# A step table and a first projection of eight weight matrices, put into one stretch of code

## The diff under test

One function, `steps_and_first_table`, takes the place of `raw_edges`, `make_steps`, `layer0`, `project` and `side_by_side`, as one block of code. ScalarE issues the loads of x's first four blocks and of the weights, SP those of the edges and then the rest of x. TensorE turns x straight from `cur`, two blocks ahead; ScalarE takes all four tiles. VectorE makes the step table in the same order of operations as before; the one matmul of its count stands ahead of block 4 of the projection, its seven sets of turnings ahead of blocks 14 to 20. The block of zeros is no longer projected (NP is 49 x 128). `agg` is allocated after the stretch.

```diff
-NP = NBA * P
+NP = NB * P
+COUNT_AT, TURNS_AT, ROWS_AFTER, WHOLE_AFTER = 4, 14, 15, 24
...
+    def steps_and_first_table():
...
+        groups = (0, 4, 12, NB)
...
+        def load_x(eng, q):
+
+            lo, hi = groups[q], min(groups[q + 1], NB - 1)
+            eng.dma_start(cur[:, lo:hi, :], x[lo * P:hi * P, :].rearrange("(b p) d -> p b d", p=P)).then_inc(x_in[q], 16)
...
+                pool.wait_ge(tiles_ready, 1)
+                pool.wait_ge(tiles_stored, 16)
+                for k in range(SC):
+                    nc.gpsimd.indirect_dma_start(
+                        out=f[:, k, :, :].rearrange("p f e -> p (f e)"), out_offset=None, in_=tiles_dram,
+                        in_offset=bass.IndirectOffsetOnAxis(ap=til_i[:, k:k + 1], axis=0)).then_inc(gth, 16)
+
+            @block.sync
+            def _(sp):
+                sp.wait_ge(cleared, 1)
...
+                load_x(sp, 1)
+                sp.wait_ge(fields_made, 3)
+                sp.dma_start(tiles_dram.rearrange("(c p) w -> p c w", p=P),
+                             f[:].rearrange("p c f e -> p c (f e)")).then_inc(tiles_stored, 16)
+                load_x(sp, 2)
+                sp.wait_ge(constants, 1)
+                sp.dma_start(cur[0:LAST, NB - 1, :], x[(NB - 1) * P:N, :]).then_inc(x_in[2], 16)
+                for i in range(NB):
+                    sp.wait_ge(taken, 4 * i + 4)
+                    sp.dma_start(t0[i * P:(i + 1) * P, :, :], ob[:, i % 4].rearrange("p (r d) -> p r d", r=R)).then_inc(stored[i % 4], 16)
+                    if i == ROWS_AFTER:
+                        sp.wait_ge(masked, 1)
+                        sp.dma_start(dloc_dram.rearrange("(c p) e -> p c e", p=P), d16[:]).then_inc(rows_out, 16)
...
+                    if i == WHOLE_AFTER:
+                        sp.wait_ge(packed, 1)
+                        sp.dma_start(whole_dram.rearrange("(o q) e -> o q e", o=1), wrow[:]).then_inc(whole_out, 16)
...
             @block.vector
             def _(dve):
...
+                nc.vector.tensor_reduce(cnt[:, NB:2 * NB], cmp_lo[:], op=ALU.add, axis=AX.X).then_inc(counted, 1)
+                dve.wait_ge(summed, 1)
+                ch.link(nc.vector.tensor_copy(cnt[:], ps[6][:, 0:2 * NB]))
...
+                nc.vector.tensor_scalar(whole[:], whole[:], -BIG, None, ALU.mult).then_inc(masked, 1)
+
+                for k in range(SC):
+                    col = slice(k * P, (k + 1) * P)
+                    dve.wait_ge(turned_in, k + 1)
+                    nc.vector.tensor_copy(dloc[:, col], ps[6][:, 0:P])
...
+            @block.scalar
+            def _(act):
+                load_x(act, 0)
+                for r in range(R):
+                    act.dma_start(w0[:, :, r * D:(r + 1) * D], w_view(w_rel[r])).then_inc(w_in[r // 2], 16)
+
+                def copy_xt(i):
+                    act.wait_ge(x_turned, i + 1)
+                    nc.scalar.copy(xt[:, i % 2].rearrange("p h e -> p (h e)"), ps[4 + i % 2][:, 0:2 * P]).then_inc(xt_ready, 1)
+                copy_xt(0)
+                for i in range(NB):
+                    for n in range(4):
+                        act.wait_ge(mm_done, 4 * i + n + 1)
+                        if n == 0 and i >= 4:
+                            act.wait_ge(stored[i % 4], 16 * (i // 4))
+                        nc.scalar.copy(ob[:, i % 4, n * 512:(n + 1) * 512], ps[n][:, 0:512]).then_inc(taken, 1)
+                        if n == 0 and i + 1 < NB:
+                            copy_xt(i + 1)
 
             @block.tensor
             def _(pe):
...
+                def turn_x(i):
+                    for q in range(3):
+                        if i == groups[q]:
+                            pe.wait_ge(x_in[q], 32 if q == 2 else 16)
+                    if i >= 2:
+                        pe.wait_ge(xt_ready, i - 1)
+                    to = ps[4 + i % 2]
+                    nc.tensor.transpose(to[:, 0:P], cur[:, i, 0:P], ident[:])
+                    nc.tensor.transpose(to[:, P:2 * P], cur[:, i, P:D], ident[:]).then_inc(x_turned, 1)
+
+                def count_steps():
+                    pe.wait_ge(counted, 1)
+                    nc.tensor.matmul(ps[6][:, 0:2 * NB], ones[:], cnt[:], start=True, stop=True).then_inc(summed, 1)
+
+                def turn_steps(k):
...
+                        pe.wait_ge(copied, k)
+                    else:
+                        pe.wait_ge(masked, 1)
...
+                for i in range(NB):
+                    if i == COUNT_AT:
+                        count_steps()
+                    elif 0 <= i - TURNS_AT < SC:
+                        turn_steps(i - TURNS_AT)
+                    pe.wait_ge(xt_ready, i + 1)
+                    for n in range(4):
+                        if i == 0:
+                            pe.wait_ge(w_in[n], 32)
+                        else:
+                            pe.wait_ge(taken, 4 * (i - 1) + n + 1)
+                        for h in range(2):
+                            mm = nc.tensor.matmul(ps[n][:, 0:512], xt[:, i % 2, h, :], w0[:, h, n * 512:(n + 1) * 512],
+                                                  start=h == 0, stop=h == 1)
+                        mm.then_inc(mm_done, 1)
+                    if i + 2 < NB:
+                        turn_x(i + 2)
```

More of the change, by code:

```diff
@@ L111, in build @@
     cur = sb("cur", [P, NBA, D], FP)
-    agg = sb("agg", [P, NBA, W4], FP)
     rows_src = sb("rows_src", [P, SP_], I32)
@@ L138, in build @@
     x2_dram = nc.dram_tensor("x2_dram", (NBA * P, D), FP, kind="Internal").ap()
-    def raw_edges(c):
-        f = sb("fields", [P, SC, NF, P], FP, c)
[L144 to L150, removed]
+    def steps_and_first_table():
+        c = ExitStack()
+        w0 = sb("w0", [P, 2, R * D], FP, c)
+        ob = sb("ob0", [P, 4, R * D], FP, c)
+        xt = sb("xt0", [P, 2, 2, P], FP, c)
+        f = sb("fields", [P, SC, NF, P], FP, c)
+        dst_i, prev_i, next_i, src_i, typ_i = (sb(f"{q}_i", [P, SC, P], I32, c) for q in ("dst", "prev", "next", "src", "typ"))
+        thr, first, num, zero, cum, cum0, shift, ids, key, rank = (sb(q, [P, NB], FP, c) for q in (
+            "thr", "first", "num", "zero", "cum", "cum0", "shift", "ids", "key", "rank"))
+        cnt = sb("cnt", [P, 2 * NB], FP, c)
+        step, blk, til, blk128, id_of = (sb(q, [P, SC], FP, c) for q in ("step", "blk", "til", "blk128", "id_of"))
+        til_i = sb("til_i", [P, SC], I32, c)
+        ind = sb("ind", [P, SC, NB], FP, c)
+        ind0 = sb("ind0", [P, SC, NB], FP, c)
+        brow = sb("brow", [1, SP_], FP, c)
+        crow = sb("crow", [1, SP_], FP, c)
+        wrow = sb("wrow", [1, 2, SP_], FP, c)
+        ordered = sb("ordered", [P, NBA], FP, c)
+        place_f = sb("place_f", [1, NBA, 2], FP, c)
+        cmp_lo = sb("cmp_lo", [P, NB, CH], FP, c)
+        cmp_hi = sb("cmp_hi", [P, NB, CH], FP, c)
+        less = sb("less", [P, NB, NB], FP, c)
+        at_rank = sb("at_rank", [P, NB, NB], FP, c)
+        d16 = sb("d16", [P, SC, P], BF, c)
+        as_rows = lambda a: a[:].rearrange("p a b -> p (a b)")[:, 0:SC * P].rearrange("p (c e) -> p c e", e=P)
+        ok, mrow = as_rows(at_rank), as_rows(less)
+        marks16 = sb("marks16", [P, SC, 2, P], BF, c)
+        whole = sb("whole", [P, 2, SC], FP, c)
+        (cleared, constants, made, numbered, edges_in, fields_made, tiles_stored, counted, summed, tiles_ready, masked, rows_out,
+         turned_in, copied, packed, whole_out) = (sem(f"{q}_s") for q in (
+             "cleared", "constants", "made", "numbered", "edges_in", "fields_made", "tiles_stored", "counted", "summed",
+             "tiles_ready", "masked", "rows_out", "turned_in", "copied", "packed", "whole_out"))
+        x_turned, xt_ready, mm_done, taken = (sem(f"{q}_l0") for q in ("x_turned", "xt", "mm", "taken"))
+        groups = (0, 4, 12, NB)
+        x_in = [sem(f"x_in_l0{q}") for q in range(3)]
+        w_in = [sem(f"w_in_l0{n}") for n in range(4)]
+        stored = [sem(f"stored_l0{u}") for u in range(4)]
+        gth = tiles_gathered
@@ L162, in _ @@
                 nc.gpsimd.memset(src_i[:, full, :], 0)
-                nc.gpsimd.memset(typ_i[:, full, :], 0)
+                nc.gpsimd.memset(typ_i[:, full, :], 0).then_inc(cleared, 1)
                 nc.gpsimd.memset(ident[:], 0.0)
+                nc.gpsimd.memset(cur[:, NB - 1:NBA, :], 0.0)
                 nc.gpsimd.memset(ones[:], 1.0)
-                nc.gpsimd.memset(eps[:], LN_EPS).then_inc(m, 1)
-                pool.wait_ge(m, 1)
+                nc.gpsimd.memset(eps[:], LN_EPS).then_inc(constants, 1)
+                pool.wait_ge(constants, 1)
                 nc.gpsimd.affine_select(out=ident[:], in_=ident[:], compare_op=ALU.not_equal, fill=1.0,
@@ L172, in _ @@
                 nc.gpsimd.iota(iota_p[:], [[0, 1]], base=0, channel_multiplier=1,
[L173 to L258, removed]
@@ L259, in _ @@
+                               allow_small_or_imprecise_dtypes=True).then_inc(made, 1)
```

(315 more changed lines are left out.)

47 lines of the change are left out of this document (4 added, 43 removed).

## The computation

```python
hx = jnp.einsum('ni,rio->rno', x, weight)          # first projection: table0, 8 relations
msg = hx[edge_type, src]
agg = jax.ops.segment_sum(msg, dst, num_segments=num_nodes)
...
x = _layernorm(x + _L0_gnn_ref(edge_index, x, edge_type_8, ...), axis=-1)
x = _layernorm(x + _L1_gnn_ref(x, edge_index, ...), axis=-1)
x = _layernorm(x + _L2_gnn_ref(x, src, dst, ...), axis=-1)     # three attention sums
x = _layernorm(x + _L3_gnn_ref(x, W, edge_index), axis=-1)
```

## The kernel as it stood

| what | before |
|---|---|
| time, median of 3 runs | 7165.9 us (7163.7 to 7167.95) |
| the profiled execution: its time / its span | 7165.8 / 7164.0 us |
| busy share PE / DVE / ACT / POOL | 71% / 59% / 41% / 67% |
| granted clock of TensorE, mean | 0.764 |
| DMA, mean | 124 GB/s |

### Its profile

One profiled execution on the slowest core, in us unless ns is written; L12 is line 12 of the kernel. 1 busy time (PEld: TensorE's weight loads), 2 busy tenths in 40 slices (PEclk: granted clock), 3 DMA queues, 4 the chain that ended last, 5 costly groups with the idle time before them and its releaser, 6 DMA issues. The chain is left out here.

```text
span 7164.0 us, 102635 instructions
## 1 busy us (share of the span) xinstructions
PE 5070.0 (71%) x16844; PEld 2940.8 (41%) x16844; DVE 4236.9 (59%) x11715; ACT 2926.1 (41%) x11762; POOL 4805.5 (67%) x5023
## 2 busy tenths in 40 slices
PE   2987767767777765777775777775677777677766
PEld 1444444443333333444443444443344444333333
DVE  3115555554444456777775777776677777544444
ACT  0320000000000016888885788886788888000000
POOL 0007777767777754777775777775777776677776
PEclk9997788777777777777776777777677777666676
DMA  3444444433333334555553455544444444333333
GB/s 107 147 149 117 117 118 118 118 104 106 106 106 106 106 86 149 141 141 141 141 141 94 138 141 140 141 140 134 131 140 140 136 140 112 103 112 112 111 112 105
DMA packets 480754, 885.79 MB, mean 124 GB/s; under 512 B 162459, under 2 KB 299205, under 8 KB 480262
## 3 DMA queue, kind: packets, MB, share of 16 engines
q0 software_dynamic: 240176, 662.04, 33.1%
q1 hardware_dynamic: 195440, 175.18, 8.0%
q10 hardware_dynamic: 44646, 43.24, 1.9%
HBM read 775.32 MB, written 102.18 MB: 122 GB/s over the span
## 5 line engine op out<-in xcount | busy, mean ns | idle before, releaser
L442 POOL DMA_INDIRECT rows_a<-table,stage_a x4992 | 4795.5, 961 | 1810.6 <-issue 1026.1
L567 PE MATMUL ps<-rows_a,hot_a 128*128 128x256 f32 (+1 forms) x4992 | 2108.3, 535 | 849.3 <-DMA rows_a<-table,stage_a 582.8
L1851 ACT ACTIVATE rows_a<-rows_a,ex_a 128x64 f32<-128x64 f32 x9984 | 2415.8, 337 | 0.0
L1911 PE MATMUL ps<-rows_a,hot_a 128*128 128x260 f32 x4992 | 1936.7, 512 | 157.9 <-DVE agg L1769 139.1
L530 DVE TENSOR_TENSOR agg<-agg,ps 128x256 f32 (+1 forms) x2496 | 1047.5, 420 | 1479.3 <-PE ps L567 1458.4
L567 PEld LDWEIGHTS ps<-rows_a,hot_a 128*128 128x128 f32 x4992 | 1070.9, 251 | 1799.3 <-DVE agg L530 899.7
L1769 DVE TENSOR_TENSOR agg<-agg,ps 128x260 f32 x2496 | 1038.0, 416 | 340.5 <-PE ps L1911 189.7
L1911 PEld LDWEIGHTS ps<-rows_a,hot_a 128*128 128x128 f32 x4992 | 1043.3, 240 | 451.2 <-issue 321.3
L1995 ACT ACTIVATE root_a<-mv_a,eps 128x1 f32<-128x1 f32 x49 | 14.4, 295 | 1039.1 <-DVE mv_a L2018 1039.1
L514 DVE TENSOR_TENSOR hot_a<-ps,dloc 128x1024 f32<-128x1024 f32 x312 | 379.1, 1217 | 0.0
L1668 DVE TENSOR_TENSOR hot_a<-ps,dloc 128x1024 f32<-128x1024 f32 x312 | 378.5, 1213 | 0.0
(11 more groups left out here) (281 smaller groups left out, 3988.1 us busy)
## 6 DMA issues: line engine op xcount, KB each, us to landing
rows_a<-table,stage_a POOLq DMA_INDIRECT x4992, 2.8
dstt_a<-dloc_dram SPq DMA_DIRECT2D x156, 512.0 KB
table<-ob SPq DMA_DIRECT2D x50, 1024.0 KB, 4.4
table<-ob_n SPq DMA_DIRECT2D x98, 130.0 KB
x_dram<-cur ACTq DMA_DIRECT2D x1, 6400.0 KB
cur<-x_dram ACTq DMA_DIRECT2D x1, 6400.0 KB, 30.4
table<-obg SPq DMA_DIRECT2D x49, 130.0 KB, 2.0
table<-ob_a ACTq DMA_DIRECT2D x49, 128.0 KB
```

The source lines that it names most:

```text
L442: nc.gpsimd.indirect_dma_start(out=rows[:, j, 0:width], out_offset=None, in_=table, in_offset=bass.IndirectOffsetOnAxis(ap=stage[:, j:j + ...
L567: nc.tensor.matmul(ps[n % banks][:, 0:width], hot[:, m % nbuf, j, :], rows[:, n % RING, :], start=True, stop=True).then_inc(step_done, 1)
L1851: ins = nc.scalar.mul(a, a, ex[:, k % GV, s, h:h + 1])
L1911: nc.tensor.matmul(ps[j % banks][:, 0:W4], hot[:, j, :], rows[:, k % GV * UG + j, :], start=True, stop=True).then_inc(step_done, 1)
```

## On the chip

The kernel now needs 1.9% less time.

The kernel took 7026.06 us (median of 8 runs, 7024.17 to 7031.47) beside 7163.09 us for the kernel before (8 runs): ratio 0.9808, 95% interval 0.9798 to 0.9819, 137 us less. The profiled execution's span is 7026.6 us.

What follows compares the result with a forecast made beforehand. TensorE's projection was taken to bound the changed stretch, the gathers what follows. Start 14 + TensorE 357 + stall 4 + end 6.5 = 381 us against 520.8, 139 us saved: 7027 us, range 7012 to 7045.

Steps and rivals of the forecast that it cites:

- the count: In the projection, ahead of block 4: the step table's count adds 0.75 us to TensorE's work.
- the whole saving: Ahead of the next stage: laying the table under the projection gives 381 us against 520.8, so 139 us saved.
- TensorE bounds the stretch: In the projection: TensorE is always busy at clock 1.00, 49 blocks of 7.03 us, 344 us.
- The table does not hold TensorE up: Beside the projection: VectorE needs 59 us from the count's copy, done by 105 us; block 14 starts near 116.
- ScalarE can take all four tiles of a block: In the projection: ScalarE's four tiles take 2.7 us of each 7 us.
- 14 us for the start: Start of the program: 14 us for block 0 of x and first weights, counting the wait for the later weights.
- Seven turnings of 1.7 us, 12 us: On TensorE among the projection's blocks: the table's seven turnings add about 1.7 us each, 12 us.
- A stall of 4 us: Early projection: first stores queue behind the large load of x with four output buffers free; 4 us, an estimate.
- 6.5 us for the end of the stage: Between the projection and the next stage: the end costs 6.5 us again.
- What follows starts and runs as before: After the projection: what follows is bound by the gathers and starts as before.
- The way named to the slower side: Uninterrupted stretch at clock 0.66: 357 us become 541, 184 us more, 7211 us in all; chance of slower 0.02.

## Looking back

### Why the prediction was right

The prediction said 7027 us (7012 to 7045); the kernel took 7026.06 us. The main cause of the 137 us is that the step table no longer stands ahead of the projection but beside it. TensorE has two parts in the table, one product that counts and seven sets of turnings. With these put back ahead of the projection's first block, and nothing else undone, the kernel was only 54.6 us faster than before, and GpSimd's first work for the next stage stood at 466.1 us in place of 381.3.

What the 139.5 us are made of, by which that first work of the next stage moved (520.8 to 381.3):

- 84.8 us are the overlap as built (466.1 - 381.3).
- 24.7 us are the order of the loads: before, the first instruction of the table waited until ScalarE had issued all of x and the weights, and the edges' loads started at 24.98 us. The kernel before with this order alone changed reached the next stage at 496.1 us in place of 520.8.
- 7.1 us are the block of zeros that is no longer projected, read as one block's length, not tried by itself.
- The rest, about 23 us, is read from the traces only. Before, VectorE stood 8.75 us ahead of the count, at the edge between two stages, while the tiles were stored; TensorE stood 9.4 us between VectorE's last operation on the table (to 118.5) and the first turning (127.9), while results of the table were stored; and 7.1 us went between the last turning (151.9) and the first product (158.9). With table and projection in one stretch but one behind the other these three are close to nothing, and the wait for the gathered tiles is 3 us shorter (13.9 to 10.9); against them stands that the edges arrive some 5 us later, beside x and the weights.

The prediction's words give the whole saving to the overlap. Its sum counts from the start of the program and takes 49 blocks, so it holds the other three parts without naming them; the number was right for more reasons than the one it gave.

Point by point:

- *TensorE bounds the stretch, 7.03 us a block, 344 us for 49 blocks, at full clock.* Right in kind: outside the wait named below, 50.00 us busy of every 50, granted clock 1.00. Measured 7.09 us a block, 347 us. The 7.03 came from dividing a window of 50 us by its 128 records, and that count takes in records cut by the window's ends; at 7.09 us a block 50 us hold 126.9.
- *The table does not hold TensorE up.* Right. VectorE needed 57.7 us from the count's copy to its last operation on the table (59 forecast) and was done at 96.8 us; the first turning came at 121.4 us, so 25 us were to spare.
- *ScalarE can take all four tiles of a block, 2.7 us of each 7.* Right: it was busy 18.44 us of 50, 2.6 us of each 7.09.
- *14 us for the start.* It cost about 10: the first product ran at 8.21 us, and its block took 9.15 us instead of 7.09.
- *Seven turnings of 1.7 us, 12 us.* Mis-sized: 6.1 us. A block with a turning took 7.96 us (114.29 to 122.25) in place of 7.09, so 0.87 us each. In the kernel before, a set's eight records start 0.21 us apart, which makes 1.7 us; among the blocks they start 0.11 us apart, about half of that.
- *A stall of 4 us, since the first stores stand behind the large load of x on one queue and only four output buffers are free.* The cause was named rightly and mis-sized; no row stood behind the 4 us. TensorE stood still for 8.9 us ahead of the sixth block and lost 2.6 us more in that block, 11.5 us. With that load in two parts, the larger one behind the fifth store, the wait was gone and the next stage started at 369.7 us, 11.6 us earlier.
- *6.5 us for the end of the stage, as before.* 6.0 us from the last product (375.3) to the next stage; before, it had been 6.1 (514.6 to 520.8).
- *What follows starts and runs as before.* Right: 6645.3 us behind that place after, 6643.2 before. That the gathers bound it was not tried.

The terms forecast sum to 381 us, and the place was 381.29. That it came so close is luck: the start, the turnings, the count and the end were set about 10 us too high together, the stall and the blocks about 10 us too low. The way named to the slower side, an uninterrupted stretch at the lower granted clock, did not happen: only the windows around the wait show less than 1.00.

### What to carry to other kernels

Where a serial chain on one engine stands ahead of a long stretch on another, and neither needs the other's result, price the overlap by the later stretch's end: its own busy time, what is put into it, and each wait that the mixing makes. Count apart what a merged stage gives for other reasons (an earlier first load, waits at stage edges), or all of it is credited to the overlap. Here one queue carried early loads and stores in program order, and the first store left at 43.3 us, behind a load of 4.6 MB, though its block was ready by 18 us: keep a large load that is needed late behind the first stores that free buffers.

### What the runs showed of the hardware

The clock's column does not show every slow stretch. In the changed kernel TensorE stood still for 8.9 us from 46.1 us on, until a copy by ScalarE was done that itself stood behind a wait for a store. These are the windows around it (busy us by engine, then clock, DMA share and GB/s):

```profile
46.10:50.00 3.90, 0.00 (x1) 0.00 (x0) 3.87 (x2) 0.00 (x0) 0.00 (x0) 0.97 1.10 357
50.00:55.00 5.00, 0.00 (x0) 0.00 (x0) 4.93 (x3) 0.90 (x3) 0.00 (x0) 0.50 1.09 386
55.00:57.00 2.00, 1.99 (x3) 0.95 (x4) 1.97 (x2) 1.43 (x3) 0.00 (x0) 0.50 1.09 386
...
60.00:64.50 4.50, 4.50 (x12) 1.90 (x11) 4.43 (x3) 1.17 (x2) 0.00 (x0) 1.00 0.66 235
```

The clock fell to 0.50, the level of 1.2 GHz, while TensorE stood, stayed there as the next block began, and was back at 1.00, 2.4 GHz, in the window from 60 us on; the block lost 2.6 us by it. The Trainium skill, "TensorE: Matmul & The Clock Gate", section "What's actually happening", says that the throttled state is the default and that activity releases it; this trace agrees here.

By that rule the first products after an idle start would be slow too, and they are. The first block took 9.10 us for its 16 records where later ones take 7.03: up to 11.75 us the weight loads of its products start 0.85 us apart, from 12.43 us on 0.43 us apart.

```profile
10.90 0.34 PEld L432 LDWEIGHTS ps<-w,xt 128*128 128x128 f32 x1 [0.52 <-issue]
11.75 0.34 PEld L432 LDWEIGHTS ps<-w,xt 128*128 128x128 f32 x1 [0.52 <-issue]
12.43 0.19 PEld L432 LDWEIGHTS ps<-w,xt 128*128 128x128 f32 x1 [0.34 <-issue]
12.86 0.19 PEld L432 LDWEIGHTS ps<-w,xt 128*128 128x128 f32 x1 [0.24 <-issue]
```

The turnings of the kernel before, after idle time, start 0.21 us apart where those put between the blocks start 0.11 us apart. Yet the column reads 1.00 in both slow places: from 0 to 20 us in the kernel after, and in this window of the kernel before.

```profile
125.00:150.00 25.00, 11.90 (x49) 7.89 (x50) 9.60 (x42) 0.00 (x0) 0.00 (x0) 1.00 0.08 23
```

Turnings of the kernel before, then of the kernel after:

```profile
142.83 0.42 PE L389 MATMUL ps<-ident,mrow 128*128 128x128 f32 x1
143.04 0.63 PE L389 MATMUL ps<-ident,fields 128*128 128x128 f32 x2
```

```profile
121.37 0.27 PE L412 MATMUL ps<-ident,fields 128*128 128x128 f32 x1
121.48 0.27 PE L412 MATMUL ps<-ident,less 128*128 128x128 f32 x1
```

That the clock itself was at its lower level there is inferred from the doubled spacing; no row shows it. A duration is therefore safer taken from records that had the neighbours it will have after the change than from the column beside it.
